# Key and query parts kept by half in memory, text copied on the chip, bulk loads in another place

**Profiler page.** How to read it: one execution, slowest core, us unless ns; L and a number is a source line. 1 busy time by engine, 2 the same in 40 slices (tenths; PEclk the granted TensorE clock), 3 DMA queues, 4 the chain that set the end, 5 groups by cost and what they waited for, 6 DMA issues and landing times.

```text
span 660.1 us, 12322 instructions
## 1 busy us (share of the span) xinstructions
PE 564.5 (86%) x4116; PEld 374.3 (57%) x4116; DVE 390.2 (59%) x1588; ACT 385.7 (58%) x963; POOL 153.8 (23%) x259
## 2 busy tenths in 40 slices
PE   7276999989999989997977878888898899898885
PEld 4144776667667766765534445455555565564552
DVE  1355555454355445435766899987877877767121
ACT  2114555665567557656655777786656756556561
POOL 6101001100110011013235475751411211202021
PEclk9555899989999999999577899899989999999997
DMA  4967410530261022003105032523523514300000
GB/s 140 229 119 170 107 47 22 126 89 7 57 175 36 8 68 56 8 15 74 36 20 107 11 93 52 106 64 74 127 69 73 131 48 97 75 27 1 26 11 10
DMA packets 61057, 46.43 MB, mean 70 GB/s; under 512 B 4265, under 2 KB 59369, under 8 KB 60997
## 3 DMA queue, kind: packets, MB, share of 16 engines
q1 hardware_dynamic: 58469, 43.62, 28.4%
q10 hardware_dynamic: 2528, 2.04, 1.1%
HBM read 28.03 MB, written 17.61 MB: 69 GB/s over the span
## 4 chain that ended last, share of the span: by engine, by line
PE 62%; DVE 19%; ACT 9%; issue 5%; DMA 3%; POOL 2%; SPq 0%; DVEq 0%; POOLq 0%; ACTq 0%
PE bank L787 21%; PE bank L763 8%; PE bank L795 8%; DVE negmax L1245 7%; PE bank L720 5%; PE bank L816 5%; PE bank L849 4%; PE bank L704 4%; ACT probs L1020 4%; DVE bank L1272 2%; DVE rest L1382 2%; DMA qstack<-q_dram 2%; DVE bank L1260 2%; PE bank L891 1%; ACT qsplit L1000 1%
## 5 line engine op out<-in xcount | busy, mean ns | idle before, releaser
L1245 DVE TENSOR_REDUCE negmax<-bank 128x2 f32<-128x154 f32 (+5 forms) x640 | 202.2, 368 | 26.3 <-PE bank L704 26.0
L1020 ACT ACTIVATE probs<-bank 128x512 f32<-128x512 f32 x280 | 153.8, 596 | 55.6 <-PE bank L720 37.5
L787 PE MATMUL bank<-early_late,probs 128*128 128x269 f32 x640 | 168.6, 406 | 9.8 <-DVE parts_out L1283 9.1
L787 PEld LDWEIGHTS bank<-early_late,probs 128*128 128x128 f32 x640 | 117.3, 193 | 45.5 <-DVE parts_out L1283 17.8
L1053 ACT ACTIVATE bank<-bank 128x256 f32<-128x256 f32 x160 | 59.3, 371 | 72.9 <-PE bank L787 72.2
L720 PE MATMUL bank<-qstack,kstack 54*128 54x256 bf16 (+1 forms) x640 | 65.2, 282 | 35.9 <-ACT probs L1020 14.3
L704 PE MATMUL bank<-kstack,qstack 48*128 48x256 bf16 x640 | 67.2, 287 | 16.4 <-DMA qstack<-q_dram 10.4
L720 PEld LDWEIGHTS bank<-qstack,kstack 54*128 54x128 bf16 (+1 forms) x640 | 20.1, 95 | 87.3 <-ACT probs L1020 44.2
L1565 POOL TENSOR_TENSOR steered<-steered,semk 128x512 f32<-128x512 f32 x40 | 51.4, 1288 | 56.8 <-ACT steered L1000 56.8
L1283 DVE COPY parts_out<-bank 128x13 f32<-128x13 f32 x160 | 24.3, 166 | 68.2 <-ACT bank L1053 67.6
L1543 POOL TENSOR_TENSOR early_late<-vals_wide,colscale 128x26 f32<-128x26 f32 x80 | 17.1, 237 | 203.7 <-PE bank L787 202.8
(11 more groups left out here) (117 smaller groups left out, 684.1 us busy)
## 6 DMA issues: line engine op xcount, KB each, us to landing
kstack<-k_dram SPq DMA_DIRECT2D x32, 240.0 KB
qstack<-q_dram SPq DMA_DIRECT2D x32, 240.0 KB, 4.8
k_dram<-ksplit SPq DMA_DIRECT2D x16, 240.0 KB, 3.6
q_dram<-qsplit SPq DMA_DIRECT2D x16, 240.0 KB, 2.4
k_dram<-ksplit SPq DMA_DIRECT2D x16, 160.0 KB, 2.7
q_dram<-qsplit SPq DMA_DIRECT2D x16, 160.0 KB, 2.0
early_late<-in_text SPq DMA_DIRECT2D x4, 512.0 KB
early_late<-in_text SPq DMA_DIRECT2D x4, 496.0 KB
```

The source lines that it names most:

```text
L787: ins = mm(out[:, 0:E + COLS], probs[:, n % 8, c, qt * P:(qt + 1) * P], text[:, batch(s) % 2, n % RING, c, 0:E + COLS], start=(c == 0), st ...
L1020: nc.scalar.activation(probs[:, n % 8].rearrange("p c q -> p (c q)"), source, ACT.Exp, scale=SCALE).then_inc(probs_ready, 1)
L1245: return nc.vector.tensor_reduce(dst[:, :, g:z], src[:, :, lo:hi].rearrange("p s (g k) -> p s g k", g=z - g), AX.X, ALU.max, negate=True)
```

**Timings so far.**

- time, median of 3 runs: 656.1 us (654.88 to 657.16)
- the profiled execution: its time, its span: 661.92 us, 660.1 us
- TensorE busy (matmul): 564.5 us, 86% of the span
- DVE, ACT, POOL busy: 59%, 58%, 23%
- mean granted TensorE clock, whole span: 0.917
- granted clock 10 to 20 us, 20 to 30 us, 60 to 70 us, 70 to 80 us: 0.92, 0.50, 0.52, 1.00
- DMA share in the same four stretches: 0.62, 1.11, 0.54, 0.42
- DMA in all: 46.43 MB, 61057 packets

**Reference program.**

```python
for l in range(4):
    q = heads(x @ Wq[l])
    k = [heads(ctx[:, a:z] @ Wk[l][g]) for g, (a, z) in enumerate(SEGS[l])]
    v = [heads(ctx[:, a:z] @ Wv[l][g]) for g, (a, z) in enumerate(SEGS[l])]
    out = sum(softmax(q @ k[g].T * scale) @ v[g] for g in segments)
    # layer 0: probs @ text -> qsem; image weights = softmax(q @ k_ip.T * scale + 0.5 * cos(qsem, ip))
    # layer 1: image scores += 0.5 * (softmax(q @ k.T over all channels) @ text) @ ip.T
    x = x + merge(out) @ Wout[l] + b[l]
```

**Change tried.** The parts in memory are kept by half of the heads, then product, then row, so that a row of a stack (10 x 256 bfloat16) is one run of 5120 bytes; before, a row was read as ten runs of 512 bytes. For this the two higher parts of a key or query are stored by two DMAs each, one a half: five stores for three. The text of a batch is loaded once into the first place of the ring, and POOL copies it to the other three (before, the load wrote all four). The constants, `wv[0]`, the contexts and x of batches 2 and 3 and the text of batch 0 are issued from ACT's queue after a wait for the first queries' stack. K(3) moves from step 2 to 12 of slot 0, Q(2) from step 5 of slot -1 to step 2 of slot 0, and both image products (VIP) stand in slot 0, where one was; VW moves by a few steps.

```diff
@@ -50,6 +50,7 @@
 NPARTS = 3
 COPIES = {"K": [slice(0, 3), slice(3, 5), slice(5, 6)], "Q": [slice(1, 6, 2), slice(0, 5, 4), slice(2, 3)]}
 CONSTANTS = 6
+STORES = 5
 ROWS = NPROD * D
 QT = S // P
 KT = T // P
@@ -157,8 +158,8 @@
 
 PLACES = {
     "filling": dict(K=[1], Q=[3], V=[13], M=[16]),
-    "before": dict(K=[1], Q=[5], NORM=[7], VIP=[7]),
-    "first": dict(K=[2], VW=[6, 10], VIP=[8], V=[11], M=[4, 13], Q=[18]),
+    "before": dict(K=[1], Q=[], NORM=[7]),
+    "first": dict(K=[12], VW=[8, 14], VIP=[6, 10], V=[11], M=[4, 13], Q=[2, 18]),
     "text": dict(FULL=[0], PT=[4], K=[2], LATE=[3, 5], SEM=[6], SEMT=[8], V=[11], M=[13], AT=[8], WT=[14], OUT=[16],
                  EARLY=[16, 19], Q=[18]),
     "after text": dict(FULL=[0], PT=[4], K=[1], LATE=[2, 3], SEM=[6], SEMT=[7], V=[11], M=[14], AT=[9], WT=[14], OUT=[16],
@@ -212,7 +213,7 @@
     keys = {}
     if ahead is not None:
         keys["K"] = [("K", ahead)]
-        keys["Q"] = [("Q", ahead)]
+        keys["Q"] = [("Q", x) for x in {-1: [], 0: [2, 3]}.get(s, [ahead])]
     if next2 is not None and layer(next2) == 1:
         for kind in ("FULL", "PT", "SEM", "SEMT"):
             keys[kind] = [(kind, next2)]
@@ -225,10 +226,9 @@
         keys["OUT"] = [("OUT", last)]
     if s == -1:
         keys["NORM"] = [("NORM", 0)]
-        keys["VIP"] = [("VIP", 0)]
     if s == 0:
         keys["VW"] = [("VW", 0), ("VW", 1)]
-        keys["VIP"] = [("VIP", 1)]
+        keys["VIP"] = [("VIP", 0), ("VIP", 1)]
     if following is not None:
         if following:
             keys["V"] = [("V", following, n) for n in range(len(v_parts(layer(following))))]
@@ -420,8 +420,8 @@
         semk = sb("semk", [P, 3, KT * S])
 
 
-        k_dram = nc.dram_tensor("k_dram", [SLOTS, NPROD, HALF * 2 * T], BF16).ap()
-        q_dram = nc.dram_tensor("q_dram", [SLOTS, NPROD, HALF * 2 * S], BF16).ap()
+        k_dram = nc.dram_tensor("k_dram", [SLOTS, 2, NPROD, HALF * T], BF16).ap()
+        q_dram = nc.dram_tensor("q_dram", [SLOTS, 2, NPROD, HALF * S], BF16).ap()
         m_dram = nc.dram_tensor("m_dram", [SLOTS, 240, S], BF16).ap()
 
 
@@ -430,6 +430,7 @@
         loaded_ctx = [sem(f"loaded_ctx{b}") for b in range(B)]
         loaded_text = [sem("loaded_text0"), sem("loaded_text1")]
         text_zeroed = sem("text_zeroed")
+        text_copied = sem("text_copied")
         vals_placed = sem("vals_placed")
         loaded_wk = [sem(f"loaded_wk{l}") for l in range(NL)]
         loaded_w = [sem(f"loaded_w{l}") for l in range(NL)]
@@ -538,6 +539,12 @@
 
             eng.dma_start(xT[:, :, b * S:(b + 1) * S], t["xT"][:, :, b * S:(b + 1) * S]).then_inc(loaded_x[b], 16)
 
+        def load_text(eng, b):
+
+            for c, rows in enumerate((P, P - NIP0)):
+                eng.dma_start(text[0:rows, b % 2, 0, c, 0:E], t["text"][0:rows, KT * b + c])\
+                    .then_inc(loaded_text[b % 2], 16)
+
         def quad_heads(j):
             return range(4 * j, 4 * j + 4)
 
@@ -559,17 +566,8 @@
                 sp.dma_start(kstack[64 * half + ROWS:64 * half + ROWS + 6, 0].rearrange("r s t -> r (s t)"),
                              t["marks0"]).then_inc(k_loaded[0], 16)
 
-            def load_text(b):
-
-                for c, rows in enumerate((P, P - NIP0)):
-                    src = t["text"][0:rows, KT * b + c].unsqueeze(1).broadcast_to([rows, RING, E])
-                    sp.dma_start(text[0:rows, b % 2, :, c, 0:E], src).then_inc(loaded_text[b % 2], 16)
-
             def load_later(s):
 
-                if s == FIRST + 2:
-                    sp.wait_ge(text_zeroed, 1)
-                    load_text(0)
                 if 0 <= s < NL - 1:
                     load(wk[s + 1][:], f"wk{s + 1}", loaded_wk[s + 1])
                     load(wv[s + 1][:], f"wv{s + 1}", loaded_w[s + 1])
@@ -577,9 +575,15 @@
             def store_part(key, split, dram, done, part):
 
                     sp.wait_ge((high_ready, rest_ready, split_ready)[part], plan.split[key] + 1)
-                    dst = dram[COPIES[key[0]][part]].rearrange("a (p x) -> p a x", p=HALF)
-                    src = split[:, part].rearrange("p h t -> p (h t)").unsqueeze(1)
-                    sp.dma_start(dst, src.broadcast_to([HALF, NPARTS - part, 2 * T])).then_inc(done, 16)
+                    rows = COPIES[key[0]][part]
+                    if part == NPARTS - 1:
+                        sp.dma_start(dram[:, rows.start].rearrange("h (p t) -> p h t", p=HALF), split[:, part])\
+                            .then_inc(done, 16)
+                        return
+                    for half in range(2):
+                        dst = dram[half, rows].rearrange("a (p t) -> p a t", p=HALF)
+                        src = split[:, part, half].unsqueeze(1).broadcast_to([HALF, NPARTS - part, T])
+                        sp.dma_start(dst, src).then_inc(done, 16)
 
             def store_parts(key, split, dram, done):
 
@@ -597,16 +601,16 @@
                         store_part(("K", k), ksplit, k_dram[k], k_stored, part)
                     else:
                         store_part(("Q", k), qsplit, q_dram[k], q_stored, part)
-                sp.wait_ge(k_stored, 48 * (k + 1))
+                sp.wait_ge(k_stored, 16 * STORES * (k + 1))
                 stack(kstack[:, batch(k)], k_dram[k], k_loaded[batch(k)])
-                sp.wait_ge(q_stored, 48 * (k + 1))
+                sp.wait_ge(q_stored, 16 * STORES * (k + 1))
                 stack(qstack[:, batch(k)], q_dram[k], q_loaded[batch(k)])
 
             def stack(dst, src, done):
 
                 for half in range(2):
-                    rows = src.rearrange("a (d s h t) -> h (a d) s t", d=D, s=NS, h=2)[half]
-                    sp.dma_start(dst[64 * half:64 * half + ROWS], rows).then_inc(done, 16)
+                    rows = src[half].rearrange("a (d x) -> (a d) x", d=D)
+                    sp.dma_start(dst[64 * half:64 * half + ROWS].rearrange("r s t -> r (s t)"), rows).then_inc(done, 16)
 
             def keys_to_stack(k):
                 if k >= B:
@@ -648,6 +652,7 @@
                     sp.dma_start(wq[:, 1:NL], t["wq"][:, 1:NL]).then_inc(loaded_wq[1], 16)
                     load(wo[:], "wo", loaded_wo)
                 if s == 0:
+                    queries_to_stack(2)
                     maxima_to_stack(0, 1)
                 if s < -1:
                     both_to_stack(s + 3)
@@ -657,7 +662,7 @@
                     if s:
 
                         sp.wait_ge(y_full, s * H * QT)
-                    load_text(s + 1)
+                    load_text(sp, s + 1)
                 if 0 < s + 1 < SLOTS:
                     maxima_to_stack(s + 1, 0)
                 if s >= 1 and layer(s - 1) == NL - 1:
@@ -665,7 +670,7 @@
                     taken(sp, ("OUT", s - 1))
                     b = batch(s - 1)
                     sp.dma_start(t["out"][:, :, b * S:(b + 1) * S], xT[:, :, b * S:(b + 1) * S]).then_inc(out_stored, 16)
-                if -1 <= s and s + 3 < SLOTS:
+                if 0 <= s and s + 3 < SLOTS:
                     queries_to_stack(s + 3)
             taken(sp, ("OUT", SLOTS - 1))
             b = B - 1
@@ -770,7 +775,7 @@
 
                 n = s * H + h
                 if h == 0:
-                    pe.wait_ge(loaded_text[batch(s) % 2], 32 * (batch(s) // 2 + 1))
+                    pe.wait_ge(text_copied, s + 1)
                 if n == 0:
 
                     pe.wait_ge(hop_taken[6], plan.hops_on_6_before_text)
@@ -1073,7 +1078,7 @@
                     dst, stored = (ksplit, k_stored) if kind == "K" else (qsplit, q_stored)
                     if s:
 
-                        act.wait_ge(stored, 48 * s)
+                        act.wait_ge(stored, 16 * STORES * s)
                     if l == 1:
                         if kind == "K":
                             if b:
@@ -1161,11 +1166,6 @@
 
             for s in range(FIRST, LAST + 1):
                 exp = 0 <= s < SLOTS
-                if s == -2:
-                    for name, dst in (("segmask", segmask), ("ident", ident), ("identb", identb),
-                                      ("spatial", spatial), ("bo", bo), ("ipmask", ipmask)):
-                        act.dma_start(dst[:], t[name]).then_inc(loaded_const, 16)
-                    act.dma_start(wv[0][:], t["wv0"]).then_inc(loaded_w[0], 16)
                 for h, keys in enumerate(hops(s)):
                     u = h % 4
                     n = s * H + h
@@ -1190,9 +1190,18 @@
                         if key[0] in ("K", "Q"):
                             middle_part(key)
                     if (s, h) == (-2, 5):
-                        for b in range(2, B):
-                            load_ctx(act, b)
-                            load_x(act, b)
+
+                        act.wait_ge(q_loaded[0], 32)
+                        for name, dst in (("segmask", segmask), ("ident", ident), ("identb", identb),
+                                          ("spatial", spatial), ("bo", bo), ("ipmask", ipmask)):
```

(20 more changed lines are left out.)

**Estimate beforehand.** The prediction took the kernel as bound by TensorE, the change acting on its fill. Stack and late wv together +1 us, moved products -3.5 us and a wait that goes -1 us made -3.5 us: 652.5 us, range 645 to 659.

**Effect.** New time over old: 1.0121, so slower.

The changed kernel took 665.17 us (median of 4, 664.27 to 665.62) against 656.63 us of the kernel before (median of 4, 654.88 to 660.34): ratio 1.0121, 95% interval 1.0072 to 1.0169, so it is 1.2% slower, clear of the noise, where 652.5 us was forecast. The profiled execution of after took 665.1 us (span 663.5 us, granted clock 0.917); the one of before took 661.92 us, more than its median. The two traces therefore lie 3.4 us apart where the medians lie 8.5 us apart, and both differences have to be explained. Ratios here leave out executions that lie over 1.5% above the fastest of their kernel, so a ratio need not be the quotient of the medians.

What follows compares the result with a forecast made beforehand.

Steps and rivals of the forecast that it cites:

- The bound and the place: Whole kernel bound by TensorE, 564.5 of 660.1 us; the change acts on the pipeline's fill, the first 66 us.
- The sooner stack: In the fill, TensorE waits for the queries' stack until 26.57 us; it should come 3 to 4 us sooner, near 23 us.
- The late wv: In the fill, wv arrives near 31.5 us, the values' product waits, and the stack's gain is lost plus about 1 us.
- The order of the products: Image product and slot 3's keys leave the half-clock fill for full clock: 3.5 us gained, about 1 us more from a wait.
- The sum: Whole kernel: +1 - 3.5 - 1 = -3.5 us, giving 652.5 us; faster 0.55, within 0.3% 0.25, slower 0.2.
- The way to the other side that was named: Slot 0's second maxima queue behind SP's stores and stack, head 8's scores wait; with late wv 660 us; slower 0.2.

**Why the prediction was wrong.**

The main cause of the measured outcome is the late load of wv: with its one DMA issue put back in front of the wait for the first stack, and nothing else, the kernel took 660.41 us where the changed kernel beside it took 668.65 us and the kernel before 659.61 us. The second cause is the price of the moved products in slot 0: with the old steps back, and the wait for wv left in, the kernel took 660.17 us, beside 659.32 us of the kernel before. Brought to one granted clock, by parallel straight lines through the spans of 102 executions of all kernels, the late wv is worth 5.0 us and the moved products 3.0 us, each +-1.1 us. The wait for wv stood in the forecast, only too small. The moved products stood in it as a gain of 4.5 us, and there the forecast failed.

Two executions of before and two of after were traced; the first of each make the first pair below, the others the second.

**The bound and the place (a kernel bound by TensorE, which the change touches in its fill): right, save that the price of it reaches through slot 0.** From the text product behind Q(3), near the end of slot 0, to the end of the kernel the first pair takes 545.0 and 544.4 us, the second 546.3 and 547.2 us. So the traces of a pair part in the first 120 us, but for 0.6 and 0.9 us.

**The sooner stack, forecast as 3 to 4 us from long runs and from bulk loads out of its way: right, at its lower end.** The first scores came 2.8 us sooner in the first pair of traces (26.57 to 23.75) and 3.3 us in the second (27.03 to 23.77). With the layout and POOL's copies alone they started at 25.41 us, so 1.2 to 1.6 us came from the layout as a whole, its five stores with the long runs; the rest came with the bulk loads out of the way (22.52 to 23.77 us in the four traces with them, or all but wv, behind the stack). The queries' stack itself landed in 7.93 and 8.93 us in the two traces of before, in 7.07 and 7.31 us with the new layout and the old loads, and in 5.20 to 5.78 us with the loads behind it.

**The late wv, forecast to take that gain back plus about 1 us: the mechanism was right, the size too small.** wv was expected near 31.5 us, by seven issues of 0.45 us, its own the last, and the 5.3 us in which it landed before. The issues came as said (23.64 us the first, 26.45 us that of wv). The landing took 5.9 us in one trace and 7.9 us in the other, beside the contexts, x and the text issued right behind it, and TensorE waited 4.90 and 6.97 us: V(0) began 2.2 and 3.8 us later than in the two traces of before, for the "plus about 1" of the forecast. The Trainium skill (DMA: Bandwidth & Descriptors, Latency and other measured facts) says that HBM's part of a DMA's fixed cost grows with load; the two landings here are longer than the 5.3 us of before, but with wv in its old place and other loads around it the landings of four traces were 5.3 to 6.4 us, so only the 7.9 us stands out, and no run here separates which load does it.

**The order of the products, forecast as -3.5 us, and -1 us for a wait that goes: the step that failed, and the one that turned the sign.** It said that the products that leave the half-clock fill free all of their 6.9 us there, with 1 us of waiting, and cost about half, 3.4 us, on a full TensorE in slot 0. Their busy time does: 1.09 us for the image product and 2.35 us for K(3). But slot 0, from the first text product to the one behind Q(3), became 6.2 us longer: 48.2 to 54.4 us in the first pair of traces, 53.7 to 54.7 us in all four traces with the new steps against 48.1 to 48.4 us in all four with the old ones. Of it, 1.32 us is K(3)'s wait for the bank of V(1), one step ahead of it, 0.47 us DVE late behind K(3)'s evacuation, and about 0.6 us the first text product with the scores behind it, of which more ran at half clock (64.66 to 69.01 us, 4.35 us, for 66.88 to 70.67 us, 3.79 us, before). With the products that makes 5.8 of 6.2 us; the last 0.4 us was not traced to a piece.

On the gain's side the fill did not give up what the products took in it. Between the two kernels that differ in the steps alone, both with the old bulk loads, the first text product came at 64.98 and at 61.34 us: 3.6 us sooner, where about 7.9 us had been counted. (The first of these traces had full clock in part of its fill, which makes the 3.6 us a low reading; against the first trace of before the gain is 66.88 - 61.34 = 5.5 us, of which 1.1 us is the sooner stack, so 4.4 us.) The wait ahead of the norm's product did not go but grew by 2.2 us, from 1.77 to 4.01 us: with Q(2) gone TensorE comes sooner to a product whose input DVE has not made yet. DVE has first to take out K(2), then two pairs of maxima, then the image keys. Of the 4.01 us, 1.3 us are three small operations on the image keys that DVE runs beside POOL's work; with the copies by POOL but the old steps, POOL's copies start at 51.05 us, behind the image keys at 49.13 us, which then take 0.16 us each, so this too came with the new steps. Q(2) had been standing in a gap, and 6.9 us of products less 2.2 us of new waiting is 4.7 us, about the 4.4 us. In the traces the step gives +6.2 - 3.6 = +2.6 us, or +1.8 us by the higher reading of the gain, and at one granted clock +3.0 to +3.3 us, where -4.5 us had been forecast.

**The sum.** In the traces, at the end of slot 0: layout and copies -2.0 us (115.08 to 113.11), new steps +2.6 (to 115.70), bulk loads behind the stack +3.4 (to 119.07), together +4.0. At one granted clock the same three are -0.5, +3.3 and +2.4 us (of the last, wv +5.0 and the other loads -2.6), together +5.2. So stack and loads, forecast at +1 us together, came to between 1.4 and 1.9 us, and the miss is that of the products. That the medians lie 8.5 and 9.0 us apart has to do with the granted clock. Executions of one and the same kernel differ by it: before spanned 648.6 us at a mean clock of 0.944 and 663.5 us at 0.904. At equal clock after lies 5.2 us above before, and its lower mean clock (0.9158 for 0.9226) goes with 2.3 us more; 1.0 and 1.5 us of the medians' differences are left over. Of the 38 executions of kernels with the new steps, the late bulk loads or both, none had a clock of 0.93 or more; of the 64 with neither, 10 had. So the change seems to keep the kernel off such executions. Why stays open: none of the eight traces is of an execution at 0.93 or more.

**The way to the other side that was named, the maxima of slot 0 late behind SP's stores: wrong.** The waits of TensorE in slot 0 name no DMA, and the longest wait for scores near it, 2.4 us behind DVE's maxima just ahead of the first text product, stood before as well.

**What to carry to other kernels.**

Before a group of loads goes behind a wait, look for the first reader of each: the constants, contexts, x and text could wait here for free, and wv cost 5 us at like clock, because an engine that runs in order came to its reader 3.7 us later. A product that is moved out of a half-empty stage frees only the time that nothing else claims, and in a full stage it pays its busy time, the bank it shares with its new neighbour and the evacuation behind it. And where executions of one program spread by 2%, compare traces by landmarks in the program and times by executions at like clock, not one span with another.

**What the runs showed of the hardware that was not expected.**

**One program, many clocks.** The kernel before, the same program on one core, ran at mean granted clocks from 0.904 to 0.944 and took 650.41 to 665.36 us in one series of 31. In all eight traces TensorE's granted clock fell to half (1.2 of 2.4 GHz) while it waited for the first stack. In five of them it stayed there up to the text stage. In three it was above half for a moment of the fill: 0.76 between 52 and 56 us with the new layout and copies alone, 0.93 between 48 and 52 us in the second trace of after, and 0.80 between 44 and 48 us with the old steps and late bulk loads, so that Q(2)'s eight matmuls took 1.95 us there where they took 3.70 us in the second trace of before:

```profile
46.07 1.95 PE L800 MATMUL bank<-xT,wq 80*80 80x256 f32 x8
```

```profile
45.77 3.70 PE L795 MATMUL bank<-xT,wq 80*80 80x256 f32 x8
```

The clock falls once more behind 300 us in all eight: between 310 and 330 us it was 0.57 to 0.62.

**DVE beside POOL.** In after POOL's copies of the text fell on the image keys of DVE (timeline of after):

```profile
49.11 1.15 POOL L1569 TENSOR_TENSOR ksplit<-rest,ksplit 80x512 bf16<-80x512 f32 x1 [27.29 <-ACT ksplit L1005]
...
49.76 0.57 DVE L1477 COPY ip_keys<-ctxT 128x16 f32<-128x16 f32 x1
50.21 1.74 POOL L1561 COPY early_late<-early_late 128x512 f32<-128x512 f32 x3
50.25 0.64 DVE L1478 TENSOR_TENSOR ipsq<-ctxT 128x16 f32<-128x16 f32 x1
50.81 0.58 DVE L1477 COPY ip_keys<-ctxT 128x16 f32<-128x16 f32 x1
51.31 0.16 DVE L1478 TENSOR_TENSOR ipsq<-ctxT 128x16 f32<-128x16 f32 x1
```

The same operations with POOL idle, before:

```profile
50.30 0.16 DVE L1468 COPY ip_keys<-ctxT 128x16 f32<-128x16 f32 x1
50.37 0.16 DVE L1469 TENSOR_TENSOR ipsq<-ctxT 128x16 f32<-128x16 f32 x1
```

Three operations of 16 columns took 0.57 to 0.64 us for 0.16 us, which is 1.3 us of the 4.01 us ahead of the norm's product. The first ends about when POOL's subtraction does (50.33 and 50.26 us), the next two about when its first two copies do (50.89 and 51.39 us, for 50.79 and 51.37 us at 0.58 us a copy). The Trainium skill (SBUF — State Buffer, SBUF: two separate sides) says that DVE and GpSimd share a pair of ports as an exclusive lock, held for a whole instruction, and that this is no split of bandwidth; these lines agree, each of the three ending within 0.1 us of the POOL operation beside it.
